# Node-table store and run-flag loads in fewer, longer rows: a graph network on one Trainium2 core

## What was changed

The node table's pieces become 56 consecutive nodes of each partition (one row of 14,784 bytes) in place of eight separate runs of seven nodes (rows of 1,848 bytes), with one activation for both index words of a piece. The loads of same_run, two of 512 bytes by 64 partitions in each group of layer 0, become four of 25,088 bytes by 64 partitions, all issued in group 35.

```diff
@@ -63,7 +63,6 @@
 PER = R // P
 PIECES = 7
 PIECE = PER // PIECES
-RUN = 7
 EARLY = 36
 SEGS = 7
 SEG = PER // SEGS
@@ -147,10 +146,6 @@
 
         arena = sb("arena", [P, PER * W])
         arena_at = [0]
-
-        def piece_of(rows_of):
-
-            return rows_of.rearrange("p (c a r) w -> p a c r w", a=PIECES, r=RUN)
 
         def carve(words, partitions=P):
             at = arena_at[0]
@@ -823,23 +818,25 @@
             act.wait_ge(place_in, 16)
             for a in range(PIECES):
                 act.wait_ge(x_in_arena[a], 16)
-            for a in range(PIECES):
-                for b in range(2):
-                    last = act.activation(piece_of(node_rows)[:, a, :, :, D + b].bitcast(I32),
-                                          place_n[:, b, :].rearrange("p (c a r) -> p a c r", a=PIECES, r=RUN)[:, a, :, :], ACT.Copy)
-                last.then_inc(node_filled, 1)
+                act.activation(node_rows[:, a * PIECE:(a + 1) * PIECE, D:W].bitcast(I32).rearrange("p j a -> p a j"),
+                               place_n[:, :, a * PIECE:(a + 1) * PIECE], ACT.Copy).then_inc(node_filled, 1)
                 act.wait_ge(node_filled, a + 1)
-                act.dma_start(piece_of(by_part(node_table))[:, a, :, :, :].rearrange("p c r w -> p c (r w)"),
-                              piece_of(node_rows)[:, a, :, :, :].rearrange("p c r w -> p c (r w)"))\
+                act.dma_start(by_part(node_table)[:, a * PIECE:(a + 1) * PIECE, :], node_rows[:, a * PIECE:(a + 1) * PIECE, :])\
                     .then_inc(node_stored, 16)
             act.wait_ge(node_stored, 16 * PIECES)
-            act.wait_ge(line_stored, 32)
 
             for l in range(L):
                 at = l * NG
 
                 def stages(i, k, late):
                     n = i * SLOTS + k
+                    if l == 0 and isinstance(n, int) and n == EARLY - 1:
+                        act.wait_ge(line_stored, 32)
+                        for c in range(2):
+                            for a in range(2):
+                                act.dma_start(same_run[xi_part(a), c * R // 2:(c + 1) * R // 2],
+                                              goes_on[a:a + 1, c * R // 2:(c + 1) * R // 2].broadcast_to([D, R // 2]))\
+                                    .then_inc(runs_in, 16)
                     if exists(n):
                         wait(act, hidden_made, 2 * (at + n - 1))
                         act.wait_ge(turned, at + n + 1)
@@ -874,10 +871,6 @@
                         s_next, use = (k + 1) % SLOTS, i + (k + 1) // SLOTS - early_uses()
                         act.wait_ge(paired[s_next], 16 * (T // 2) * (use + 1))
                         act.activation(near_half(0, s_next), paired_rows[s_next][:, :, :], ACT.Copy).then_inc(copied, 1)
-                    if l == 0 and exists(n):
-                        for a in range(2):
-                            act.dma_start(same_run[xi_part(a), bass.ds(n * G, G)],
-                                          goes_on[a:a + 1, bass.ds(n * G, G)].broadcast_to([D, G])).then_inc(runs_in, 16)
                     if has_step(l, g):
                         act.wait_ge(rows_made, at + g + 1)
                     if l < L - 1 and exists(g):
@@ -1140,7 +1133,7 @@
                         make_ahead(n, i, k)
 
                 if l == 1:
-                    dve.wait_ge(runs_in, 16 * 2 * NG)
+                    dve.wait_ge(runs_in, 16 * 4)
                 over_layer(dve, l, stages, lag=2, first=2 if l == 0 else 1)
```

## The computation

```python
def _edge_conv(x, src, dst, w1, bb1, w2, bb2):
    xi = x[dst]
    xj = x[src]
    m = jnp.concatenate([xi, xj - xi], axis=-1)
    h = jax.nn.relu(m @ w1 + bb1) @ w2 + bb2
    agg = jax.ops.segment_sum(h, dst, num_segments=N)
    cnt = jax.ops.segment_sum(jnp.ones((dst.shape[0],), h.dtype), dst, num_segments=N)
    return agg / jnp.maximum(cnt, 1.0)[:, None]
for l in range(3):
    x_l = _edge_conv(x_l, src, dst, W1[l], b1[l], W2[l], b2[l])   # relu after the first two
out = _layernorm(x + x_l)
```

## Baseline

| | |
|---|---|
| median of three runs (lowest to highest) | 2155.07 us (2154.84 to 2156.0) |
| profiled execution, its time | 2154.84 us |
| its span | 2153.1 us |
| GpSimd busy | 1588.0 us (74%) |
| TensorE busy | 1459.2 us (68%) |
| VectorE busy, ScalarE busy | 1268.6 us, 1268.3 us (59% each) |
| chain that ended last | POOL 52%, issue 27%, DMA 14% |
| node_table store, issue to landing | 7 of 1848.0 KB, median 20.5 us |
| same_run loads (arena<-goes_on) | 196 of 32.0 KB |

### Its profile

One profiled execution on the slowest core, in us unless ns is written; L12 is line 12 of the kernel. 1 busy time (PEld: TensorE's weight loads), 2 busy tenths in 40 slices (PEclk: granted clock), 3 DMA queues, 4 the chain that ended last, 5 costly groups with the idle time before them and its releaser, 6 DMA issues.

```text
span 2153.1 us, 38048 instructions
## 1 busy us (share of the span) xinstructions
PE 1459.2 (68%) x6587; PEld 746.2 (35%) x6587; DVE 1268.6 (59%) x3215; ACT 1268.3 (59%) x2823; POOL 1588.0 (74%) x1662
## 2 busy tenths in 40 slices
PE   6851878777776677688888888688888888800000
PEld 2320444333333333344444444344444444400000
DVE  7980655333333333466666666466666666668877
ACT  7950545544444444355555555466666666668888
POOL 7777777777777777577777777577777777667776
PEclk9985999988888888799999999899999999955555
DMA  7869999333333323344444444355555555545555
GB/s 166 172 150 288 238 234 219 73 65 62 62 62 64 64 61 62 59 81 78 80 78 80 80 79 78 61 100 103 107 106 105 106 104 107 101 121 158 155 151 137
DMA packets 532648, 239.93 MB, mean 111 GB/s; under 512 B 380683, under 2 KB 502288, under 8 KB 532616
## 3 DMA queue, kind: packets, MB, share of 16 engines
q0 software_dynamic: 52704, 64.96, 18.6%
q1 hardware_dynamic: 318560, 88.40, 17.8%
q10 hardware_dynamic: 161352, 86.23, 14.9%
HBM read 142.62 MB, written 95.54 MB: 111 GB/s over the span
## 4 chain that ended last, share of the span: by engine, by line
POOL 52%; issue 27%; DMA 14%; DVE 3%; PE 2%; SPq 1%; POOLq 1%; DVEq 0%; ACT 0%; ACTq 0%
POOL rows L584 44%; DMA rows<-edge_rows,idx 7%; POOL paired_rows L607 5%; DMA xi_rows<-rows 2%; POOL rows L631 2%; DMA idx<-start_of 2%; DMA rows<-x_in,idx 1%; DVE arena L1158 1%; DVE arena L1178 1%; PE feat_ps L709 1%; DMA rows<-node_table,idx 1%; PE hidden_ps L767 1%; PE value_ps L735 1%; DMA idx<-dst_row 0%; DMA idx<-src_i 0%
## 5 line engine op out<-in xcount | busy, mean ns | idle before, releaser
L584 POOL DMA_INDIRECT rows<-edge_rows,idx x784 | 740.4, 944 | 271.0 <-issue 228.2
L767 PE MATMUL hidden_ps<-arena,w_sb 128*128 128x512 f32 x1176 | 617.8, 650 | 22.3 <-ACT arena L847 12.5
L584 POOL DMA_INDIRECT rows<-node_table,idx x392 | 389.8, 994 | 119.5 <-issue 117.9
L855 ACT ACTIVATE arena<-value_ps,b_sb 64x256 f32<-64x256 f32 x588 | 275.9, 469 | 315.3 <-PE value_ps L735 300.0
L871 ACT ACTIVATE arena<-hidden_ps,b_sb 128x512 f32<-128x512 f32 x588 | 394.8, 686 | 95.3 <-PE hidden_ps L767 79.4
L709 PE MATMUL feat_ps<-ident,rows 128*128 128x128 f32 x1176 | 200.3, 295 | 348.8 <-DMA rows<-edge_rows,idx 130.2
L847 ACT ACTIVATE arena<-feat_ps 64x512 f32<-64x512 f32 (+1 forms) x294 | 174.3, 593 | 375.2 <-PE feat_ps L709 325.8
L735 PE MATMUL value_ps<-arena,w_sb 128*64 128x256 f32 x2352 | 351.9, 424 | 0.4 <-ACT arena L871 0.4
L1081 DVE TENSOR_TENSOR_SCAN arena<-arena,feat_ps 64x512 f32<-64x512 f32 (+1 forms) x196 | 250.5, 1278 | 158.1 <-PE feat_ps L709 155.4
L1109 DVE TENSOR_TENSOR_SCAN arena<-mask_ps,arena 65x512 f32<-65x512 f32 x196 | 250.4, 1278 | 146.8 <-ACT arena L855 144.0
L709 PEld LDWEIGHTS feat_ps<-ident,rows 128*128 128x128 f32 x1176 | 131.4, 147 | 584.6 <-issue 316.1
(11 more groups left out here) (111 smaller groups left out, 1197.5 us busy)
## 6 DMA issues: line engine op xcount, KB each, us to landing
edge_rows<-made_all ACTq DMA_DIRECT2D x392, 128.0 KB
rows<-edge_rows SPq DMA_DIRECT2D x196, 128.0 KB
rows<-edge_rows,idx POOLq DMA_INDIRECT x980
node_table<-arena ACTq DMA_DIRECT2D x7, 1848.0 KB, 20.5
arena<-x_in ACTq DMA_DIRECT2D x7, 1792.0 KB, 11.7
early<-x_in SPq DMA_DIRECT2D x28, 448.0 KB
next_rows<-early SPq DMA_DIRECT2D x28, 448.0 KB
rows<-x_in SPq DMA_DIRECT2D x98, 128.0 KB
```

Of the source, the lines that this page charges most:

```text
L584: pool.indirect_dma_start(out=places[:, t, :], out_offset=None, in_=table, in_offset=bass.IndirectOffsetOnAxis(ap=idx[k][:, t:t + 1], axis ...
L767: pe.matmul(hidden_ps[:, h, :], w1_sb[:, l, h * P:(h + 1) * P], feat[b][:, :], start=True, stop=True).then_inc(hidden_made, 1)
L855: last = act.activation(value[b][0:D, e * G // 2:(e + 1) * G // 2], value_ps[e * D:(e + 1) * D, :], ACT.Identity, bias=b2_sb[e * D:(e + 1) ...
```

## A guess before measuring

The prediction took GpSimd's train of gathers as the bound: 2155 + 17 (store) + 2 (burst of run loads) - 3 (crowded stretch) = 2171 us, less if starving is partial; it forecast 2168 us, range 2147 to 2186.

## On the chip

| | before | changed |
|---|---|---|
| median (lowest to highest) | 2155.53 us (2154.84 to 2159.45) | 2184.97 us (2181.28 to 2188.4) |
| profiled execution, its time | 2154.84 us | 2185.53 us |
| its span | 2153.1 us | 2183.7 us |
| GpSimd busy | 1588.0 us | 1588.1 us |

A forecast was written before the change was run, and what follows sets the result against it.

The forecast's parts named there:

- GpSimd bounds the kernel and a gap is not made up: Whole kernel: GpSimd's train of indirect gathers, one every 1.2 to 1.25 us, sets the end; gaps in it are not recovered.
- The store starves the short rows, 17 us: Node table's store, 152 to near 190 us: small packets take turns with long ones, so GpSimd stalls about 17 us.
- 0.67 was forecast: Node table's store: a packet of 14,784 bytes takes 0.67 us, eight times the 84 ns reckoned for one before.
- The burst of run loads costs 0 to 5 us: Group 35: the 6.4 MB burst lasts 18 us against GpSimd's lead, adding 0 to 5 us; the sum takes 2.
- three groups of 7.5 us: Group 35: how far GpSimd was said to run ahead when the burst of run loads comes.
- 3 us return in the crowded stretch: 220 to 380 us: some 5% of the traffic leaves with the small loads, returning an estimated 3 of 17.5 us.
- The 14 gathers: 220 to 380 us, kernel before: 114 gathers issued where 128 would fit, 17.5 us lost to crowded queues.
- The way to the other side: Strongest rival: turns go by bytes, nothing starves, little over 3 us is gained, 2150 us; chance of faster 0.27.

## Review

### Why the prediction had the right direction and too small a time

The change made the kernel slower by 29.4 us, 2155.53 to 2184.97 us (ratio 1.0133, 1.0111 to 1.0154), where 2168 was forecast with 2147 to 2186 as the range. GpSimd, whose train of gathers sets the end, ran dry twice, 19.2 us during the node table's store and 16.9 us behind the run loads; before, its longest wait in that part of the kernel was 1.8 us. The cause is the long rows on ScalarE's DMA queue: with all three queues at work, each DMA engine served them row by row in turn, and the index loads and xi_rows stores, which are many short rows, got through at the pace of the long ones. For the run loads a run that changed the row length alone shows this. For the store the turns are counted, but the length of the rows was not changed alone.

- **GpSimd bounds the kernel and a gap is not made up.** Right in the main. GpSimd's busy time is 1588 us in both kernels, and it was 34.7 us late at the last gather of layer 0 (861.2 and 895.9 us), 32.4 at the start of layer 1 and 30.6 at the last gather (2142.6 and 2173.2). In the kernels with one hole a part did not show in the time: holes of 16.8 and 16.5 us cost 12.6 and 10.9 us.

- **The store starves the short rows, 17 us.** The size was near: GpSimd's first gather from the node table came 18.0 us later (197.8 to 215.8 us), and a store to xi_rows took 27.2 us in place of 9.9. A long row took 0.57 us where 0.67 was forecast; that forecast had divided the time of 7,525 packets by the store's 7,168. That turns go by row is shown by counts: with the long store alone 744 packets of ScalarE's queue and 744 of SyncE's passed from 160 to 185 us; with rows half as long it was 1,338 to 1,267; and in the changed kernel, behind the run loads, 33, 33 and 33 packets of the three queues from 435 to 440 us. With the store alone long the kernel took 12.6 us more. The Trainium skill (DMA: Bandwidth & Descriptors, Queues, rings and completion order) says that each engine goes round the queues that have work, and changes over only after a whole packet, which typically holds 9 to 17 descriptors. The going round agrees with the traces; in these stretches a turn was a single row by the counts, since 33 packets are only two for each of 16 engines.

- **The burst of run loads costs 0 to 5 us.** This step failed, and it is most of the miss: the hole was 16.9 us, and with the run loads alone changed the kernel took 2163.26 us in place of 2152.34, with a hole of 16.5 us. The starving by turns, which the prediction had for the store, was not applied here; the burst was held against GpSimd's lead as a length of 18 us, from 6.4 MB at the store's 0.36 MB/us. It was twice as long: the last load landed 34.7 us after its issue, and 4.39 MB passed on ScalarE's queue from 418 to 440 us, 0.2 MB/us. What GpSimd waited for was a load of 2 KB, the pair index. It stood behind another index load in SyncE's queue, so 16 rows had to pass on each engine, at most one for each row of 25 KB; from 420 to 425 us none passed. It landed 35.2 us after its issue, and GpSimd's lead ran out 19.5 us after that issue (438.2 us), where three groups of 7.5 us had been reckoned. That this is also the length of the burst is no accident: the four loads are 16 long rows for each engine.

- **Row length and not the bytes.** The same four loads, at the same moment, in rows of 3,584 bytes in place of 25,088, took 2150.53 us beside 2153.22 of the kernel before (ratio 0.9989, 0.9976 to 1.0002), with no wait of GpSimd over 0.8 us behind them, though the DMA engines were just as full and the bytes passed no faster (0.2 MB/us). That settles it for the run loads. For the store it is not settled. The fourfold row (7,392 bytes in place of 1,848) cost 13.9 us with the same bytes, as much as the eightfold one (12.6), though SyncE's queue passed 1,267 packets in place of 744; why half the row length did not shorten the stall (15.6 us, and 16.8) is open. Both kernels also queue the pieces sooner: the last is issued at 160.4 and 159.4 us in place of 175.8.

- **3 us return in the crowded stretch, since the small loads of same_run leave it.** Not seen there: from 220 to 380 us GpSimd issued 113 gathers and before 114. With the run loads alone changed it reached the group after the first 36 only 0.3 us earlier. The 14 gathers that the prediction counted as lost to crowded queues there were not lost in waits: GpSimd's waits in that stretch are the usual 0.3 us, but a gather keeps it busy for 1.10 us on average (125.56 us for 114), against 0.92 later (30.25 for 33), and with the change still 1.11 (125.86 for 113).

- **The way to the other side**, that turns go by bytes and nothing starves (2150 us), is refuted by the counts.

Layer 0's end is a place that the sum did not have. GpSimd's wait for the last stores there was 18.3 us in the trace before and 16.0 in the changed one. It was 14.5 to 16.1 us in all six other kernels, also in the one that had no hole, so the 2 us may belong to that one execution of the kernel before and not to the change.

Open: the long store alone cost 12.6 us and the long run loads alone 10.9, 23.5 together, on one chip, the whole 29.4 on another. The traces place most of the 6 us. At the last gather of layer 0 these two kernels were 17.1 and 15.4 us late, 32.5 together, and the whole 34.7; at the first of layer 1 they were 15.0 and 11.6 late, 26.6 together, and the whole 32.4. So about 2 us lie in the holes (the first alone was 16.8 us there and 19.2 here, in programs that are alike up to that point) and nearly 4 in that wait at layer 0's end, whose 18.3 us of before are subtracted twice in the sum of the parts. Issuing the long run loads one at a time, three groups apart, still took 2162.45 us (ratio 1.0045, 1.003 to 1.006); two smaller holes of 5.6 and 3.5 us account for only part of that.

### What to carry to other kernels

Longer rows can make a transfer faster, as they did the store here, and still be the worst for its neighbours. Before lengthening a row, count the short rows for each DMA engine that the bounding engine waits for on the other queues, multiply them by the time of one long row, and hold that against the lead: here 16 rows times 2.2 us, about 35 us, against a lead of 19.5. Rows of 1,848 bytes in the store and of 3,584 in the loads kept the gathers running; rows of 7,392 and 14,784 bytes in the store and of 25,088 in the loads did not. Cutting rows very short has a price of its own: four loads of 3,136 rows each held their issuing engine for 26.6 us.

### What the runs showed of the hardware that was not expected

- A transfer of a few KB can take as long as the burst beside it: 2 KB of indices landed after 35.2 us. Its 128 rows of 16 bytes are 8 turns on each engine, and as many for the index load ahead of it; the queue's counts show one packet more for each engine and load (432 packets for three index loads).
- One DRAM row sent to 64 partitions moved at about 0.2 MB/us (4.39 MB in 22 us), while the node table's store of 14,784-byte rows moved 9.82 MB in 25 us, 0.39 MB/us. With rows of 3,584 bytes the same loads moved 2.13 MB in 11 us, so the row length is not the reason; what the reason is was not tried.
- Longer rows made the store itself only a quarter faster in the same stretch: 9.82 MB in place of 7.81 from 160 to 185 us.
